# A graph layer with routed experts: pairs of 128-row tiles with plain 32-bit products in the expert tail, and five smaller changes before it

### What does this kernel compute?

```python
xn = layernorm(x)
agg = segment_sum(w[:, None] * (xn @ Wgnn)[dst], src, 6250)     # sums over edges
gnn = relu(agg + bias + xn)
mix = linear-attention layer of xn (8 heads, feed-forward 1024, two layer norms)
x = x + gnn + mix
z = layernorm(x) * gamma + beta
p = softmax of the two largest of (z @ Wr + br)                 # 2 of 8 experts
y = sum over the two experts e of p_e * (gelu(z @ W1[e] + b1[e]) @ W2[e] + b2[e])
out = x + y                                                     # W1: 256x512, W2: 512x256
```

### What was edited?

- *Pairs.* A work item of the tail is a pair of 256 rows of one expert (`NPAIR` = 56 in place of 105 tiles); a step is four pairs, the ring of loads five, four ahead. The products are plain 32-bit ones, with no split. ACT copies the pair's W1 to a fixed place (`take_up`), DVE copies its b1 columns (`choose`), PE makes the hidden layer already turned (`up`), ACT takes the gelu from PSUM with the bias, PE multiplies with W2 (`down`), DVE weighs two halves, POOL adds in two scatters.
- *Order of a step.* The first four sends of the group stand ahead of the step's first add and the other four ahead of its second. The group's shares and positions, the list of pairs, and the tails come with the step's first pair. The first step needs three groups sent, before it needed two. `turned` and `routes` of the next group stand at the step's last pair, `ranked` at its first.
- *Sums read on chip.* `read` takes `R` for all groups; `agg` is gone. Residual and normalised rows are loaded into three and two buffers, two or three groups ahead.
- *Weights.* They are loaded straight into place: four experts with the first tail loads, which then are 6.5 MB, and four after the last sum. The broadcast b1 of 2 MB becomes 8 small loads of columns.
- *R* is zeroed by one DMA on SP's queue (6.55 MB), which waits for the last rows of the sort to be normalised; POOL's memset is gone. Constants of the tail on POOL wait only for the last feed-forward product.
- *Kept flags.* The flags of the first 12 batches are kept on chip (`flags`, `KEPT` = 12), and the sort does not make these again.
- *Empty slots.* The slots are set at the start from `blank`, whose index field counts 0 to 115, and no longer from zeros.

The core of the diff:

```diff
+KEPT = 12
-RING = 6
-AHEAD = 4
-STEP = 8
+RING = 5
+AHEAD = RING - 1
+STEP = 4
...
-                              zeros[:, :]).then_inc(slots_zero, 16)
+                              blank[:, :, :].rearrange("p t c -> p (t c)")).then_inc(slots_zero, 16)
...
+            sp.dma_start(R[...], zeros[...].to_broadcast(...)).then_inc(r_zero, 16)
-            pool.memset(R[:, :, :], 0.0)
...
             def pair(i, nb, nxt, kept):                        # DVE, sort
-                flag(i * 2 + 1, 1, i * 2 + (NQ + 1))
+                if not kept:
+                    flag(i * 2 + 1, 1, i * 2 + (NQ + 1))
                 locate(i * 2, 0)
                 position(i * 2, 0, kept)
                 spread_out(i * 2, 0)
...
-                if nb or nxt:
+                if (nb or nxt) and kept < 2:
                     flag(i * 2 + 2, 0, i * 2 + (NQ + 2))
...
             for g in range(LEAD):                              # POOL, tail
-                send(g, 0, STEP)
-            for i in range(NTILE):
+                send(g, 0, TOPK * GB)
+            for i in range(NPAIR):
                 k, j = i // STEP, i % STEP
-                add_tile(i)
-                if k < STEPS and j == 7:
-                    send(k + LEAD, 0, 2)
-                if 0 < k <= STEPS and j < 3 and k + LEAD - 1 < FULL:
-                    send(k + LEAD - 1, 2 * j + 2, 2 * j + 4)
+                if k < STEPS and j < 2:
+                    send(k + LEAD, 4 * j, 4 * j + 4)
+                if k == STEPS - 1 and j < 2:
+                    send_tails(4 * j, 4 * j + 4)
+                add_pair(i)
...
+            for i in range(NPAIR + 1):                         # PE, tail
+                k, j, n = i // STEP, i % STEP, i // STEP + LEAD
+                if i < NPAIR:
+                    e = up(i)                  # 8 products of 128 x 256
+                if j == 3 and n < FULL:
+                    turned(n + 1, blocks(n + 1))
+                if i + 1 < NPAIR:
+                    tz(i + 1)                  # 4 transposes
+                if i:
+                    down(i - 1, before_e)      # 8 products of 128 x 256
+                if j == 3 and n < FULL:
+                    routes(n + 1, blocks(n + 1))
+                if k < STEPS and j == 0:
+                    ranked(n, blocks(n))
...
+            for i in range(NPAIR):                             # DVE, tail
+                following = choose(i + 1) if i + 1 < NPAIR else None
+                if k < STEPS and j == 0:
+                    weigh_shares(n)
+                    settle(n)
+                    list_pairs((k + 1) * STEP, ...)
+                if j == 1 and n < FULL:
+                    read(n + 1)
+                    spread_of(n + 1)
+                if j == 2 and n < FULL:
+                    norm(n + 1)
+                if j == 3 and n < FULL:
+                    prefer(n + 1)
+                    mark(n + 1)
+                weigh(i, e)
```

More of the change, by code:

```diff
@@ L332, in program @@
         posf = alloc(late, "posf", [P, TOPK, GB])
[L333 to L338, removed]
+        pos_r = [alloc(late, f"pos_r{r}", [P, TOPK, GB], I32) for r in range(ZB)]
         tail_f = alloc(late, "tail_f", [P, E])
@@ L367, in program @@
-        xb = work[:, 3, :].rearrange("p (t d) -> p t d", d=D)
+        below = alloc(late, "below", [P, 435])
+        w_all = alloc(late, "w_all", [P, E, 2, HC * D])
+        y = [work[:, k, :].rearrange("p (t d) -> p t d", d=D) for k in range(3)]
+        xb = [work[:, 3 + k, :].rearrange("p (t d) -> p t d", d=D) for k in range(2)]
         late.close()
@@ L1047, in _ @@
                         transposes(nb, h1, (6, 7), trh_done)
-            def split_product(to, a, b, first, last):
-                for n, (s, m) in enumerate(((0, 0), (0, 1), (1, 0))):
-                    ins = pe.matmul(to, lhsT=a(s), rhs=b(m), start=(first and n == 0), stop=(last and n == 2))
-                return ins
             def turned(g, nb):
@@ L1096, in expert @@
-            def expert(i):
+            turned(1, GB)
+            ranked(0, GB)
+            routes(1, GB)
+            ranked(1, GB)
+            turned(2, GB)
+            routes(2, GB)
+            ranked(2, GB)
+            turned(3, GB)
+            routes(3, GB)
+            def tz(i):
+                pe.wait_ge(zt_in[i % RING], 16 * (i // RING + 1))
+                pe.wait_ge(ztt_done, i)
+                for c in range(KC):
+                    for t in range(2):
+                        last = pe.transpose(ps[0][:, c * PT + t * P:c * PT + (t + 1) * P], zt[i % RING][:, t, c * P:(c + 1) * P], ident[:, :])
+                last.then_inc(tz_done, 1)
@@ new lines, in up, with down @@
+                return e
+            def down(i, e):
+                q = i % 2
+                pe.wait_ge(gelu_done, i * 2 + 2)
+                pe.wait_ge(y_done, i)
+                for t in range(2):
+                    for f in range(HC):
+                        last = pe.matmul(ps[3][:, t * D:(t + 1) * D], lhsT=h_t[q][:, f, t * P:(t + 1) * P],
+                                         rhs=w_all[:, ds(e, 1), 1, f * D:(f + 1) * D].rearrange("p e n -> p (e n)"),
+                                         start=(f == 0), stop=(f == HC - 1))
@@ L1226, in _ @@
             pack(NQ - 1, 1)
-            def high_parts(p):
-                e, a = ORDER[p], p % 4
-                act.wait_ge(stage_in[a], 32 * (p // 4 + 1))
-                for n in range(2):
-                    act.activation(w_all[:, e, 0, n, :], stage[a][:, n, :], ACT.Copy).then_inc(whi_done, 1)
             def weigh_edges(s):
@@ new lines, in weigh @@
+                seq(dve.tensor_tensor(out=y_w[q][:, :, :], in0=ps[3][:, :].rearrange("p (t d) -> p t d", d=D),
+                                      in1=b2_b[:, ds(e, 1), :].to_broadcast([P, 2, D]), op=ALU.add))
+                for t in range(2):
+                    last = dve.tensor_scalar(out=y_w[q][:, t, :], in0=y_w[q][:, t, :], scalar1=zt[i % RING][:, t, D:D + E][:, ds(e, 1)],
+                                             scalar2=None, op0=ALU.mult)
+                last.then_inc(y_done, 1)
```

615 lines of the change are left out of this document (267 added, 348 removed).

### Where does the old version spend its time?

The page is one execution under the profiler, slowest core; times in us unless marked ns, Lnnn a source line. Parts: engine busy times, 40 slices in busy tenths (PEclk is TensorE's granted clock), DMA queues, the critical chain, the costliest instruction groups (busy, mean ns, idle before and its releaser), DMA issues.

```text
span 3441.7 us, 45376 instructions
## 1 busy us (share of the span) xinstructions
PE 2577.5 (75%) x10870; PEld 1934.4 (56%) x10870; DVE 2352.2 (68%) x5310; ACT 1247.5 (36%) x2681; POOL 2218.2 (64%) x2110
## 2 busy tenths in 40 slices
PE   5888888668777786786787687687687644888886
PEld 2677777545445454564554555465455533777774
DVE  7999999745555647657657666666766657887863
ACT  0111111044444444344353444344343413444432
POOL 2355555577777777777777777777777733544552
PEclk9666666579999888998898898899899856999998
DMA  3111110064454543554544445445444386555445
GB/s 126 39 34 34 34 34 26 12 127 118 125 122 114 116 116 114 127 121 120 123 118 125 120 115 128 116 117 128 116 108 117 114 200 206 135 125 123 101 89 115
DMA packets 418865, 370.20 MB, mean 108 GB/s; under 512 B 248648, under 2 KB 357232, under 8 KB 418256
## 3 DMA queue, kind: packets, MB, share of 16 engines
q0 software_dynamic: 105424, 247.55, 28.6%
q1 hardware_dynamic: 304720, 110.37, 13.7%
q10 hardware_dynamic: 8496, 9.75, 0.8%
HBM read 299.09 MB, written 74.81 MB: 109 GB/s over the span
## 4 chain that ended last, share of the span: by engine, by line
PE 26%; DVE 25%; issue 9%; DVEq 7%; DMA 6%; POOL 4%; ACT 2%; SPq 1%; POOLq 0%; ACTq 0%
DVE R L1567 10%; PE ps L929 9%; DVEq L1558 6%; PE ps L1003 5%; PE ps L995 5%; PE ps L1053 3%; POOL rows L766 3%; DMA total<-y_w,zt 2%; DMA rows<-support,t_dst 2%; DVEq L1567 1%; DVE is_low L1554 1%; DMA zt<-routed 1%; PE ps L963 1%; DVE xnT L1627 1%; PE ps L946 1%
## 5 line engine op out<-in xcount | busy, mean ns | idle before, releaser
L766 POOL DMA_INDIRECT rows<-support,t_dst x1624 | 1592.0, 980 | 502.1 <-issue 461.4
L929 PE MATMUL ps<-rows,hot 128*128 128x256 f32 x3248 | 918.8, 437 | 394.9 <-DVE R L1567 337.5
L1567 DVE TENSOR_TENSOR R<-R,ps 128x256 f32 x1624 | 682.8, 420 | 742.7 <-PE ps L929 304.6
L929 PEld LDWEIGHTS ps<-rows,hot 128*128 128x128 f32 x3248 | 687.8, 220 | 619.1 <-issue 309.8
L1243 ACT ACTIVATE hot<-is_low,t_w 128x128 f32<-128x128 bf16 x1624 | 689.3, 513 | 183.6 <-DVE is_low L1554 133.7
L740 POOL DMA_INDIRECT slots<-rec,st_pos x224 | 322.0, 1438 | 342.7 <-issue 197.6
L873 PE MATMUL ps<-spread,piece 128*104 128x96 bf16 x1568 | 306.3, 372 | 51.1 <-DVE spread L1476 50.9
L873 PEld LDWEIGHTS ps<-spread,piece 128*104 128x104 bf16 x1568 | 301.4, 286 | 63.1 <-DVE spread L1476 34.3
L810 POOL DMA_INDIRECT total<-y_w,zt x105 | 167.1, 1591 | 242.0 <-DMA total<-y_w,zt 175.9
L1053 PE MATMUL ps<-w_all,h_s 128*128 x1260 | 176.4, 290 | 36.4 <-DVE h_s L1894 35.7
L1053 PEld LDWEIGHTS ps<-w_all,h_s 128*128 128x128 f32 x1260 | 160.7, 191 | 62.1 <-issue 58.8
(11 more groups left out here) (261 smaller groups left out, 3303.5 us busy)
## 6 DMA issues: line engine op xcount, KB each, us to landing
rows<-support,t_dst POOLq DMA_INDIRECT x1624, 2.8
zt<-routed SPq DMA_DIRECT2D x105, 134.0 KB, 2.2
xa<-in_x SPq DMA_DIRECT2D x24, 512.0 KB
out<-total SPq DMA_DIRECT2D x1, 6250.0 KB, 22.5
xin<-in_x SPq DMA_DIRECT2D x12, 512.0 KB
support<-sup_sb ACTq DMA_DIRECT2D x12, 512.0 KB, 3.0
xf<-in_x SPq DMA_DIRECT2D x12, 512.0 KB
xnb<-xb SPq DMA_DIRECT2D x12, 512.0 KB, 3.4
```

Source lines behind the costliest of these rows:

```text
L766: pool.indirect_dma_start(out=rows[h][:, j, :], out_offset=None, in_=support, in_offset=bass.IndirectOffsetOnAxis(ap=t_dst[a][:, col:col + ...
L929: last = pe.matmul(ps[q][:, t * D:(t + 1) * D], lhsT=hot[o][:, q * 2 + t, :], rhs=rows[h][:, q * 2 + t, :], start=True, stop=True)
L1567: dve.tensor_tensor(out=there, in0=there, in1=ps[q][:, t * D:(t + 1) * D], op=ALU.add).then_inc(carried, 1)
```

### How long did it take before?

| what | us |
|---|---|
| median of three runs | 3434.48 (3428.58 to 3439.33) |
| profiled execution, its own time | 3443.41 |
| its span in the profile | 3441.7 |
| mean granted TensorE clock, share of full | 0.829 |
| busy: PE, DVE, ACT, POOL | 2577.5, 2352.2, 1247.5, 2218.2 |

### Faster or slower?

The kernel now needs 0.54% less time.

The changed kernel took 3416.43 us (median, 3414.96 to 3419.82), the kernel before 3435.98 in the same comparison. The ratio is 0.9946, 95% interval 0.9933 to 0.9958: faster by 0.54%, some 19 us, where 22 were forecast. The profiled execution took 3419.82 us, its span is 3418.1.

A forecast was written before the change was run, and what follows sets the result against it. Each stage had its own limit: DVE and PE in the sort, POOL in aggregation, DVE and DMA in the prelude, PE in the loop. -11 - 8 - 14 + 11 = -22 gave 3412 us at the median, range 3376 to 3444.

The forecast's parts named there:

- Sort: Sort: kept flags shorten a two-batch turn by 1.6 to 1.8 us until `place` stands behind the products; 11 us gained.
- The start: Start of the sort: the first two flags, before any sort product, give their 3.1 us in full.
- Last gathers: End of aggregation: spreading empty slots over 116 rows makes the last landing earlier; 8 us gained, ends 0 and 15.
- 2.5 MB more ... laid against the gathers, and part of this falls before the last gathers land: Last gathers: extra early loads, 9 us of traffic at 285 GB/s, take away part of the gain from spread slots.
- The upper end, 15: Last gathers: if the same row makes them slow, the last landing comes about 15 us earlier (17.6 - 2.8).
- Prelude: Last sum to a tile's first transposes: 82.2 us falls to 68, a gain of 14; ends 10 and 18.
- Loop: Tile loop: pipeline fill, nine steps, 15 pairs and the ending sum to 540.5 us, so +11; ends -7 and +30.
- 9 x 41: Loop: nine steps of four pairs at 41 us each, 369 us in all.
- PE as the loop's bound: Loop: PE sets it, with steps about 38 us and the loop 27 shorter than forecast; 3378 us, chance 0.20.
- Rival 2: Sort and last gathers: kept flags give only the start (3 us), the gathers 0; 3431 us, chance 0.15.
- Rival 3: Loop: PE's clock falls at both waits of a step (`norm` and the load); middle 3437 us, chance 0.10.
- Rival 4: Loop: POOL's sends set the step, growing it by up to 7.2 us; 3449 us up, chance 0.10.

The follow-up runs named there:

- kept_six: The changed kernel with 6 kept flags in place of 12; 3423.91 us, ratio 0.9961 to the kernel before.
- before_spread: The kernel before with one part of the change alone, empty slots counting 0 to 115; 3428.84 us, ratio 0.9970.
- zero_pieces: The changed kernel with R zeroed in four DMAs of 1.6 MB, each in another turn of the sort; 3413.30 us, ratio 0.9928.
- zero_slots: The changed kernel with empty slots set to zero again, all pointing at row 0; 3433.91 us, ratio 0.9989.
- early_two: The changed kernel with two experts' weights (2 MB) in place of four (4 MB) in the early loads; 3417.84 us in one run.
- sends_first: The changed kernel with all eight sends of a group ahead of the first add of a step; 3375.59 us, ratio 0.9819.

### Why was the prediction right, and where its steps were not?

*Sort, forecast -11, measured -12.5.* The mechanism was right and is shown (kept_six): `place` stops a turn's gain at 1.6 to 2.2 us, and six turns gave 9.6 where 8.0 were forecast. Two other sizes were off and cancelled. The start gave 7.6 us and not 3.1, as the rows of the first stage show; before, then after (start, us, engine, line):

```profile
3.45 10.75 POOL L707 MEMSET R<- 128x12800 f32 x1
...
13.39 1.65 DVE L1374 TENSOR_SCALAR ed<-eb 128x1568 int32<-128x1568 int32 x1 [12.34 <-DMA ec<-in_edge_weight]
...
15.96 2.11 DVE L1376 TENSOR_SCALAR eb<-eb 128x1568 int32<-128x1568 int32 x1
...
22.38 40.73 DVE L1382 TENSOR_TENSOR onehot<-bkt,iota_b 128x2744 bf16<-128x2744 bf16 x26 [1.18 <-PE ps L841]
```

```profile
12.36 0.98 DVE L1363 TENSOR_SCALAR ed<-eb 128x1568 int32<-128x1568 int32 x1 [11.31 <-DMA ec<-in_edge_weight]
...
14.26 0.97 DVE L1365 TENSOR_SCALAR eb<-eb 128x1568 int32<-128x1568 int32 x1
```

POOL's `memset` of R ran from 3.45 to 14.2 us, and two of DVE's passes over the edges, one beside it and one beside the POOL constants queued behind it, took 1.65 and 2.11 us; without it the same two take 0.98 and 0.97. The first of the two ends 0.84 us after the `memset`, here and in before_spread, where it starts 2.92 us before that end and takes 3.76: beside the `memset` it hardly moves. No run takes the `memset` alone out. I had put the memset at nothing, off the path. The kept flags also wait for no reading of a former flag (1.18 us in the last line of before), the edges came 1.0 us earlier in this run, and with the two flags' 3.1 that makes 7.1 of the 7.6. And the DMA that took its place cost 4.1 us (zero_pieces); the prediction had called it hidden, from a mean share of 0.10. A share of busy time said nothing of a transfer that comes all at once and stands ahead of small scatters.

*Last gathers, forecast -8, measured -15.9.* The cause was right (zero_slots); the step that failed is "2.5 MB more ... laid against the gathers, and part of this falls before the last gathers land". It cost 0.4 us (early_two), which is within the spread of the profiles. In the changed kernel these loads are issued from 2729 to 2749; while they run gathers land in 5.6 to 6.8 us, but from 2760 on in 2.8 or less, ten us before the last gather is issued. The upper end, 15, was the plain reading of the earlier trace rows, and nearly right.

*Prelude, forecast -14, measured -14.2.* The time was right, its last link not quite. Rows after: the last sum, the first send, the third group's positions, the last send, the first transposes.

```profile
2775.45 0.98 DVE L1555 TENSOR_TENSOR R<-R,ps 128x256 f32 x2 [1.95 <-PE ps L930]
...
2808.33 1.05 POOL L790 DMA_INDIRECT routed<-zx,pos_r  x1 [31.29 <-DVE pos_r L1792]
...
2826.56 0.23 DVE L1792 CAST pos_r<-posf 128x8 int32<-128x8 f32 x1
...
2838.09 0.97 POOL L790 DMA_INDIRECT routed<-zx,pos_r  x1 [0.30 <-issue]
...
2844.38 1.09 PE L1092 MATMUL ps<-ident,zt 128*128 128x128 f32 x4 [4.61 <-issue]
```

The positions are there 50.4 us after the last sum (51 forecast). But POOL's sends are by then a queue: 24 of them run back to back from 2808.33 at 1.29 us each, and the last starts at 2838.09, where the last of eight from 2826.8 would have started at 2835.7. From last send to transposes are 6.3 us, not 7.95. The two errors cancel. No run takes the parts of this stage apart (splits, third buffer, sums on chip), so their single prices are argued from the rows and not shown.

*Loop, forecast +11, measured +21.1.* The step that failed is a term of the sum: "9 x 41". From the first transposes to the first X it took 49.8 (48 forecast), the nine steps 377.2 (369), the rest 123.7 (123.5). The pair was 7.35 and not 7.5. Of the 8.2 us in the nine steps 2.7 are rounding in the forecast itself, whose parts give 39.6 + 1.7 = 41.3 a step and not 41. A step of the changed kernel, its window, then its chain on POOL, then on PE:

```profile
3003.13:3045.24 42.11, 34.64 (x173) 30.22 (x173) 20.52 (x86) 19.20 (x32) 21.20 (x16) 0.91 0.50 116
```

```profile
3021.06 1.55 POOL L811 DMA_INDIRECT total<-y_w,zt  x1 [6.27 <-issue]
...
3024.78 0.99 POOL L790 DMA_INDIRECT routed<-zx,pos_r  x1 [0.30 <-issue]
...
3028.63 1.67 POOL L790 DMA_INDIRECT routed<-zx,pos_r  x1 [0.30 <-issue]
3030.60 1.61 POOL L811 DMA_INDIRECT total<-y_w,zt  x1 [0.30 <-issue]
...
3038.35 0.96 POOL L790 DMA_INDIRECT routed<-zx,pos_r  x1 [0.30 <-issue]
```

```profile
3004.02 4.92 PE L1119 MATMUL ps<-w_all,h_t 128*128 x16
...
3014.45 3.62 PE L1119 MATMUL ps<-w_all,h_t 128*128 x16
...
3022.25 3.62 PE L1119 MATMUL ps<-w_all,h_t 128*128 x16
...
3038.88 1.09 PE L1055 MATMUL ps<-ident,zx 128*128 128x128 f32 x8 [2.22 <-DVE zx L1740]
3045.23 1.11 PE L1092 MATMUL ps<-ident,zt 128*128 128x128 f32 x4 [5.25 <-DMA zt<-routed]
```

X, the end of the products of the former step's last pair, is the end of PE's second line, 3018.07; its last line is where the next step starts. Over steps 1 to 8 the first add starts at X + 2.3 to 3.0 (1.9 by the forecast's count), the sends at X + 6.1 to 6.7 (5.9), the next pair's first add at X + 11.2 to 12.7, as in five of the eight groups one send takes 1.2 to 2.0 us, the last send at X + 19.0 to 20.4 (18.4), the load's transposes at X + 25.6 to 27.2 (26.4), and what remains takes 14.3 to 16.2 (15.0 with the clock's part). So the chain was the one forecast: its links up to the last send come 0.6 to 2.0 us later, and the last one is shorter (6.6 to 7.1 us from last send to transposes, not 7.95). The last step is 43.6, since eight scatters of tails stand ahead of its load, which I had not priced: its transposes come at X + 29.4, 3 us more. The chain was then shown to be the bound by shortening it (sends_first).

*The rivals.* Of PE as the loop's bound nothing came true in this kernel; it is near with the other order. Rival 2 is refuted for the gathers by zero_slots and for the sort by kept_six. Rival 3, the clock's fall at both waits, did not come, though a step has a clock of 0.91 in place of 0.96. A step still has one stretch at the lower level (1.2 GHz); it is longer: by these means the clock is low for 7.6 us of a step in place of 3.4. Windows of the changed kernel at the start of the step and at its end, columns as in the earlier trace rows:

```profile
3003.00:3006.50 3.50, 3.38 (x10) 2.93 (x11) 0.00 (x0) 1.65 (x2) 0.00 (x0) 0.50 1.01 322
3006.50:3010.00 3.50, 3.50 (x23) 3.15 (x21) 0.77 (x2) 0.00 (x0) 0.00 (x0) 0.98 0.45 145
...
3042.00:3046.00 4.00, 0.77 (x4) 0.78 (x5) 0.00 (x0) 0.00 (x0) 1.10 (x1) 0.50 0.91 168
```

The clock falls while PE waits for the load and is back at full 3.5 us into the step shown. The Trainium skill's rule (TensorE: Matmul & The Clock Gate, "HAM oscillation — how this bites in real kernels") agrees with the one stretch in each step. In this step the longer stretch cost no more than the forecast's: what is added lies in PE's wait (0.50 from 3042 to 3046, in which PE worked 0.77 us), and in the work behind it 3.38 us at half clock are 1.7 us lost, the 1.7 of the sum (the first products take 4.92 us in place of 3.62, first two lines of PE above). Rival 4 had the right queue: POOL's sends set the step, but at about their usual pace, with at most one long send in a group.

### What carries over to other kernels?

Padding that points many gathers at one row can cost at the end what the real rows never cost: spread it over a few rows, four were enough here. In an in-order queue, put the work that the next load waits for ahead of work that nobody waits for soon: moving four scatters ahead of one pair's adds took 42.6 us off the loop, more than the whole change had given. And a mean share of a resource doesn't price a burst: look at who has small transfers in its time.

### What was not expected of the hardware?

Reads of one row: 22 gathers of 128 times the same 1 KB row land about 1.84 us apart in zero_slots, slower than POOL's 1.26 us, so that the wait for a landing grows from 6.7 to 18.9 us, while the DMA engines are 0.95 busy for only 98 GB/s in the kernel before; spread over 116 rows the last nine land in 2.7 to 2.8 us. A `memset` on POOL all but holds DVE's integer pass beside it (3.76 and 1.65 us in place of 0.98, each time done 0.84 us after the `memset`). While a 6.5 MB DMA runs (0.90 of the engines' time over 29 us), scatters of another queue wait up to 8.06 us for a landing.
